# Attention masks of a transformer kernel: triangles in 64 by 64 corners, the rest in spare rows of the stacks

## The edit

The products with 64 rows of contraction that add the triangle now write only the two 64 by 64 corners on the diagonal of each 128 by 128 block: the four of a unit use the four quarters of the array, by rows and by columns, each with half as many columns as before and a quarter of the rows times columns. Everything else of the causal mask lies in spare rows: in the key stack a row that marks the key's block of 64, in the query stack NEG where the query's block lies ahead of it. The cross masks keep one product per half of the array for the first 64 keys; the other 13 go through spare rows too. The spare-row copy to the stacks grows from 8 to 16 rows, and each cross layer gets its rows of the mask by the copy that cleared them before. The start gains a selection of rows by products of the identity, copies to SBUF on ScalarE, and copies to the stacks; the mask tables on VectorE shrink from 2.6 + 2.6 + 5.6 us to 3.0 + 3.0 us by the planner's costs. The costs in the planner change, the offsets (`SHIFT`) do not.

```diff
@@ steps: the planner's costs
-        return n * (t + 3) * P / 2400 + 0.015, 2 * n * (t + 1) * P * 1.04e-3 + 0.065
+        return n * ((t + 1) * P + HALF) / 2400 + 0.015, 2 * n * (t + 1) * P * 1.04e-3 + 0.065
-            pe, dve = unit(t, k) if n == 1 else (0.41, 0.71)
+            pe, dve = unit(t, k) if n == 1 else (0.25, 0.71)
-                pe = (0.33 if v < 2 else 0.44) if n == 1 else 0.65
+                pe = (0.255 if v < 2 else 0.28) if n == 1 else 0.44
-        before = [("scores", b, g, v) ...] if n == 2 else []
+        before = [("masks", 0, 1)] + [("scores", b, g, v) ...] if n == 2 else []
-            c += [(("masks", 0, k), [("dve", 2.6 if k < 2 else 5.6)], ...) for k in range(3)]
+            c += [(("masks", 0, k), [("dve", 3.0)], ...) for k in range(2)]
@@ the slots before the layers
-                 [(w, b, 0) for w in ("mean", "var") for b in range(B)])
+                 [("mean", b, 0) for b in range(B)] + [("rows", 0, i) for i in range(2)] + [("var", b, 0) for b in range(B)])
@@ SyncE
-            eng.dma_start(stack[MROW:P:MSTEP, :, :], src).then_inc(landed, 16)
+            if src.shape[0] == SPARE:
+                src = src.rearrange("x (o t) -> x o t", o=1).broadcast_to([SPARE, PAIRS, src.shape[1]])
+            eng.dma_start(stack[r:P:STEP, :, :], src).then_inc(landed, 16)
...
+            sp.wait_ge(s_copied, 2)
+            for b in range(B):
+                spare_rows(sp, KST[b], MROW, KROWS[:, :], s_rows)
+                spare_rows(sp, QST[b], MROW, FILL[:, :], q_landed[b])
...
-                    extra_rows(sp, QST[b], FILL[:, :], q_landed[b])
+                    rows = XROWS[0:SPARE, b * L:(b + 1) * L] if at[0] == 2 else FILL[:, :]
+                    spare_rows(sp, QST[b], MROW, rows, q_landed[b])
@@ max_scores (self, queries on the partitions)
-                for half in range(2):
+                for c in range(2):
+                    rows, o = slice(c * HALF, (c + 1) * HALF), keys - P + c * HALF
                     for a in range(2):
                         r = slice(a * HALF, (a + 1) * HALF)
-                        mm = pe.matmul(bank[:, :, keys - P:keys], IDH[r, half, :],
-                                       TRIQ[r, half:half + 1, :].broadcast_to([HALF, n, P]),
-                                       start=False, stop=(half == 1), skip_group_check=True)
+                        bank = slot[rows, a * 512:a * 512 + n * keys].rearrange("p (h k) -> p h k", k=keys)
+                        mm = pe.matmul(bank[:, :, o:o + HALF], IDB[r, own(a)], repeated(TRIQ[r, own(a)], n),
+                                       start=False, stop=True, skip_group_check=True)
@@ max_cross_scores
-                for half in range(2):
-                    for a in range(2):
-                        mm = pe.matmul(slot[...n * S], IDH[r, half, :], CBQ[r, half, ...].broadcast_to([HALF, n, S]),
-                                       start=False, stop=(half == 1), skip_group_check=True)
+                for a in range(2):
+                    mm = pe.matmul(bank[:, :, 0:HALF], CBK[r, b * L + t * P:b * L + (t + 1) * P],
+                                   repeated(IDB[r, own(a)], n), start=False, stop=True, skip_group_check=True)
@@ self_scores: as in max_scores, with TRIK; 128 columns of a block become 64 in each of four quarters
@@ cross_scores
-                for half in range(2):
-                    for a in range(2):
-                        mm = pe.matmul(slot[0:S, a * 512:(a + 1) * 512], IDH[r, half, 0:S],
-                                       CBK[r, half, b * L:(b + 1) * L], start=False, stop=(half == 1),
-                                       skip_group_check=True)
+                for a in range(2):
+                    mm = pe.matmul(slot[0:HALF, a * 512:(a + 1) * 512], IDB[r, own(a)], CBK[r, b * L:(b + 1) * L],
+                                   start=False, stop=True, skip_group_check=True)
@@ the start: a choice of rows on VectorE, two pieces "rows" of products on TensorE, their copies on ScalarE
+            pe.wait_ge(s_choice, N_CHOICE)
+            for i in range(2):
+                ...
+                    mm = pe.matmul(W.at(u, 0)[0:SPARE, k * 512:k * 512 + width],
+                                   AROWS[:, 2 * i + k, :, :].rearrange("p a d -> p (a d)"), of, start=True, stop=True)
```

More of the change, by code:

```diff
@@ L48 @@
 MSTEP = HALF // MROWS
+SPARE = P // STEP
 VW = 2 * HD
@@ L125, in steps @@
                   (("low", b, 2), [("dve", 1.06), ("sp", 1.8)], [("qc", b)])]
-        before = [("scores", b, g, v) for g in range(NG) for v in range(A_SLOTS)] if n == 2 else []
+        before = [("masks", 0, 1)] + [("scores", b, g, v) for g in range(NG) for v in range(A_SLOTS)] if n == 2 else []
         c.append((("fill", b, n), [("sp", 0.75)], before))
         if n == 2 and b == 0:
-            c += [(("masks", 0, k), [("dve", 2.6 if k < 2 else 5.6)], [("masks", 0, k - 1) if k else ("low", 0, 0, "dve")]) for k in range(3)]
+            c += [(("masks", 0, k), [("dve", 3.0)], [("masks", 0, k - 1) if k else ("low", 0, 0, "dve")]) for k in range(2)]
         stacked = [("high", b, 0), ("low", b, 0), ("high", b, 1), ("low", b, 1)] if n == 1 else \
-            [("high", b, 2), ("low", b, 2), ("kclow", 0), ("masks", 0, 2)]
+            [("high", b, 2), ("low", b, 2), ("kclow", 0), ("masks", 0, 1)]
         stacked.append(("fill", b, n))
@@ L502, in build @@
         ONESD = sb("ones_d", [P, P])
[L503 to L510, removed]
+        TRIQ = sb("tri_q", [P, P], BF16)
+        TRIK = sb("tri_k", [P, P], BF16)
+        CBK = sb("cross_bias_k", [P, B * L], BF16)
+        SEGC = sb("seg_cols", [P, B * NT], I32)
+        LASTC = sb("last_key_cols", [P, 3, B * NT])
         KIDX = sb("kidx", [P, 2, 2])
@@ L644, in build @@
         N_ZEROS = 2 * B + 3
-        N_FIRST, N_TABLES, N_HALVES = 16 * (B + 1), 16 * (1 + len(PERMUTED)), 32 * len(HALVED)
-        N_SEGS, N_CONST = 16 * (2 * len(HALVED_MASKS) + 3), 16 * len(TILES)
+        N_FIRST, N_TABLES, N_HALVES = 16 * (B + 1), 16 * (1 + len(PERMUTED)), 16 * len(TRIANGLES)
+        N_SEGS, N_CONST = 16 * 10, 16 * len(TILES)
         N_LATE = 16 * len(late)
-        N_MASK = 15
-        N_ONES = 16 * (B + 1)
+        N_MASK = 6
+        N_LAST = 3
+        N_ROWS = 16 * B
+        N_CHOICE = 9
         def m_count(b, l, n, p):
@@ L754, in do @@
                     sp.wait_ge(W.full(u, k), W.count(u, k))
-                    extra_rows(sp, QST[b], FILL[:, :], q_landed[b])
+                    if l == 0 and at[0] == 2:
+                        sp.wait_ge(s_mask, N_MASK)
+                        spare_rows(sp, QST[b], MROW + 1, XROWS[SPARE:, b * L:(b + 1) * L], q_landed[b])
+                    rows = XROWS[0:SPARE, b * L:(b + 1) * L] if at[0] == 2 else FILL[:, :]
+                    spare_rows(sp, QST[b], MROW, rows, q_landed[b])
                 elif s == "low" and at[0] != 1:
@@ L809, in _ @@
                 general(("mean", b, 0), 0, ONESD[:, :], XO[b][:, :])
+            pe.wait_ge(s_choice, N_CHOICE)
+            for i in range(2):
+                u = ("rows", 0, i)
+                pe.wait_ge(W.free(u, 0), W.count(u, 0))
+                of = IDB[:, 0:S]
+                if i == 0:
+                    of = IDB[:, 0:STEP].rearrange("p (m o) -> p m o", o=1).broadcast_to([P, STEP, HALF])
+                for k in range(2):
+                    width = L if i == 0 else S
+                    mm = pe.matmul(W.at(u, 0)[0:SPARE, k * 512:k * 512 + width],
+                                   AROWS[:, 2 * i + k, :, :].rearrange("p a d -> p (a d)"), of, start=True, stop=True)
+                mm.then_inc(W.full(u, 0), 1)
             for b in range(B):
@@ L883, in do, with own, repeated @@
                     mm.then_inc(W.full(piece, l), 1)
+            def own(a):
+                return slice(a * HALF, (a + 1) * HALF)
+            def repeated(table, n):
+                return table.rearrange("r (o k) -> r o k", o=1).broadcast_to([HALF, n, HALF])
             def max_scores(u, l):
@@ L966, in self_scores @@
                 n = len(blocks)
-                apart = blocks[-1][2] if n > 1 else 512
-                for half in range(2):
+                apart = blocks[-1][2]
+                for c in range(2):
+                    rows = slice(c * HALF, (c + 1) * HALF)
                     for a in range(2):
                         r = slice(a * HALF, (a + 1) * HALF)
-                        bank = slot[:, a * 512:(a + 1) * 512]
-                        tri = TRIK[r, half, :]
+                        o = a * 512 + c * HALF
                         if n == 1:
-                            diagonal = bank[:, 0:P]
+                            diagonal, tri = slot[rows, o:o + HALF], TRIK[r, own(a)]
                         else:
-                            diagonal = bank[:, 0:apart + P].rearrange("p (h k) -> p h k", k=P)[:, ::apart // P, :]
-                            tri = TRIK[r, half:half + 1, :].broadcast_to([HALF, n, P])
```

(77 more changed lines are left out.)

90 lines of the change are left out of this document (36 added, 54 removed).

## The computation

```python
def sdpa(q, k, v, bias):
    s = jnp.einsum('bhqd,bhkd->bhqk', q, k) * scale + bias
    return jnp.einsum('bhqk,bhkd->bhqd', jax.nn.softmax(s, axis=-1), v)
causal_bias = jnp.where(i[None, :] <= i[:, None], 0.0, NEG)[None, None]
allowed = (j <= seg_ids[:, :, None]) & (j > seg_ids[:, :, None] - 128)   # j < 77
cross_bias = jnp.where(allowed, 0.0, NEG)[:, None]
for l in range(4):
    q, k, v = ...                       # of rmsnorm(x, n1[l]); rope on q and k
    x = x + merge_heads(sdpa(q, k, v, causal_bias)) @ Wo[l].T + bo[l]
    qc, kc, vc = ...                    # qc of rmsnorm(x, n2[l]); kc, vc of the memory, 77 keys
    x = x + merge_heads(sdpa(qc, kc, vc, cross_bias)) @ Wo_c[l].T
    h3 = rmsnorm(x, n3[l])
    x = x + silu(h3 @ Wg[l].T) * (h3 @ Wu[l].T) @ Wd[l].T
```

## Baseline

| what | value |
|---|---|
| time, median of 3 runs | 884.28 us (882.12 to 885.02) |
| time of the profiled execution | 884.23 us |
| its span in the profile | 882.4 us |
| TensorE matmuls busy | 701.2 us, 79% |
| TensorE weight loads busy | 328.1 us, 37% |
| VectorE busy | 524.9 us, 59% |
| ScalarE busy | 407.1 us, 46% |
| GpSimd busy | 61.3 us, 7% |
| mean granted clock of TensorE | 0.917 of full speed |
| chain of waits, share by engine | TensorE 48%, VectorE 29%, ScalarE 8%, issue 6%, DMA 5% |

### Its profile

The page is one execution under the profiler, slowest core; times in us unless marked ns, Lnnn a source line. Parts: engine busy times, 40 slices in busy tenths (PEclk is TensorE's granted clock), DMA queues, the critical chain, the costliest instruction groups (busy, mean ns, idle before and its releaser), DMA issues.

```text
span 882.4 us, 13896 instructions
## 1 busy us (share of the span) xinstructions
PE 701.2 (79%) x5748; PEld 328.1 (37%) x5750; DVE 524.9 (59%) x858; ACT 407.1 (46%) x547; POOL 61.3 (7%) x107
## 2 busy tenths in 40 slices
PE   3677897876788969677889696878887859599997
PEld 1334442323344514233444242434442314254442
DVE  4899843456968434579674354897644564732412
ACT  2117486442365764334567553255674536332300
POOL 4102000010110000110100001110000000000000
PEclk9769999898999988989999898999998969799999
DMA  3604212021130130301302203021022000000000
GB/s 103 171 21 156 91 42 89 16 62 39 52 93 30 44 100 3 94 15 49 87 31 61 82 2 100 12 72 43 32 67 61 20 25 16 0 1 1 0 13 12
DMA packets 30973, 44.23 MB, mean 50 GB/s; under 512 B 7077, under 2 KB 22949, under 8 KB 30655
## 3 DMA queue, kind: packets, MB, share of 16 engines
q1 hardware_dynamic: 26558, 31.91, 12.0%
q0 software_dynamic: 4352, 11.44, 4.2%
HBM read 12.48 MB, written 0.52 MB: 15 GB/s over the span
## 4 chain that ended last, share of the span: by engine, by line
PE 48%; DVE 29%; ACT 8%; issue 6%; DMA 5%; SPq 4%; POOL 0%; another core or an unknown queue 0%; ACTq 0%; DVEq 0%; POOLq 0%
DVE mx L1476 15%; PE wide L1028 8%; PE wide L1133 6%; PE wide L805 5%; ACT prob L1205 4%; PE wide L873 3%; DMA qstack<-part 3%; PE wide L1141 3%; PE wide L874 3%; PE wide L1046 3%; SPq L672 3%; PE wide L964 2%; PE wide L881 2%; PE wide L824 2%; DMA sin_t<-in_sin 2%
## 5 line engine op out<-in xcount | busy, mean ns | idle before, releaser
L1476 DVE TENSOR_REDUCE mx<-wide 128x2 f32<-128x768 f32 (+4 forms) x240 | 234.6, 1032 | 96.7 <-PE wide L906 48.6
L1205 ACT ACTIVATE prob<-wide 128x1024 f32<-128x1024 f32 (+1 forms) x224 | 216.0, 1023 | 97.5 <-PE wide L978 61.0
L900 PE MATMUL wide<-kstack,qstack 64*128 64x512 bf16 (+3 forms) x512 | 69.8, 332 | 40.5 <-issue 18.4
L1028 PE MATMUL wide<-prob,va 128*32 128x512 f32 (+3 forms) x1024 | 75.5, 435 | 10.7 <-ACT prob L1205 4.8
L964 PE MATMUL wide<-qstack,kstack 64*128 64x384 bf16 (+3 forms) x512 | 64.1, 316 | 22.3 <-DVE mx L1476 20.3
L906 PE MATMUL wide<-tri_q,ident_halves 64*128 64x128 bf16 (+2 forms) x704 | 64.0, 264 | 0.0
L1209 ACT ACTIVATE oa<-wide 128x512 f32<-128x512 f32 x64 | 38.3, 600 | 53.0 <-PE wide L1028 52.8
L1169 ACT ACTIVATE ra<-wide,eps 128x512 f32<-128x512 f32 x34 | 23.2, 684 | 83.6 <-PE wide L805 59.9
L978 PE MATMUL wide<-tri_k,ident_halves 64*128 64x256 bf16 (+1 forms) x640 | 57.4, 259 | 0.0
L1133 PE MATMUL wide<-qstack,wv_t 128*128 128x512 f32 x128 | 56.0, 593 | 0.1
L1028 PEld LDWEIGHTS wide<-prob,va 128*32 128x32 f32 x1024 | 35.3, 109 | 48.8 <-issue 39.7
(11 more groups left out here) (196 smaller groups left out, 989.8 us busy)
## 6 DMA issues: line engine op xcount, KB each, us to landing
qstack<-part SPq DMA_DIRECT2D x96, 128.0 KB
kstack<-part POOLq DMA_DIRECT2D x48, 128.0 KB, 2.9
od<-oa SPq DMA_DIRECT2D x16, 256.0 KB, 2.4
on<-oa POOLq DMA_DIRECT2D x16, 256.0 KB, 2.7
w<-in_w SPq DMA_DIRECT2D x4, 832.0 KB, 4.8
wv_t<-in_wv SPq DMA_DIRECT2D x1, 2048.0 KB, 10.9
w<-in_w SPq DMA_DIRECT2D x4, 320.0 KB, 2.8
w<-in_w SPq DMA_DIRECT2D x4, 256.0 KB, 3.7
```

The costliest lines, as they stand in the source:

```text
L900: pe.matmul(slot[:, o:o + keys], QST[b][r, i0 + k, t * P:(t + 1) * P], KST[b][r, i0 + k, 0:keys], start=(k == 0), stop=False, skip_group_c ...
L1028: mm = pe.matmul(W.at(u, l)[32 * j:32 * j + 32, kt * P:L], operand, probs, start=(kt == 0), stop=(kt == NT - 1 or s == "cvalues"))
L1205: nc.scalar.activation(PR[0:rows, E.buffer(piece, l), :], W.at(piece, l)[0:rows, :], ACT.Exp, scale=SCALE).then_inc(W.free(piece, l), 1)
L1476: v.tensor_reduce(MX[b][:, p, t, :, i:i + n], banks.rearrange("p a (h k) -> p a h k", k=k), AX.X, ALU.max).then_inc(W.free(piece, l), 1)
```

## On the chip

Slower: a run takes 6.6% more time than it did.

The changed kernel takes 941.86 us (median, 938.83 to 945.38) against 883.2 us for the kernel before measured beside it: ratio 1.0664, 95% interval 1.0613 to 1.0716, so 59 us slower. The profiled execution took 944.24 us, its span is 942.4 us.

The account below looks back on a forecast made before the run. No engine was taken as full, with TensorE and its hand-overs leading except where VectorE ties in the maxima. 884 us less 22 for TensorE's saving plus 8 for the new order gave 870 us, range 850 to 892.

Parts of the forecast that it names:

- No engine is full, TensorE is the fullest: From 50 to about 690 us: TensorE fullest, 40.2 and 41.4 us of two 50 us stretches; VectorE ties where maxima are reduced.
- The four quarters run at once, 154,000 column steps go at 0.59 ns, so 90 us of TensorE's time: Mask products in self and cross maxima and scores: fewer column steps take 90 us off TensorE's 701 busy us.
- A quarter of TensorE's saving shows in the time, 22 us: Where TensorE leads the chain, a quarter of the 90 us saved shortens the kernel: 22 us.
- 8 us given back for the order: All engines' orders: new planner costs with offsets fitted to the old ones reshuffle them, costing 8 us.
- The start hides, 0 to 2 us: Start: added small copies hide behind first layer's loads and norms, 0 to 2 us; shorter VectorE mask tables give about that back.
- The final part stays: The part after about 690 us keeps its time.
- The way named to a slower end: Maxima collide with the other row's norms and rope on VectorE: 32 us lost against 22 won, 894 us; slower had 0.21.

## Afterwards

### Why the prediction was wrong

The prediction was 870 us (850 to 892) with faster at 0.72; measured were 942 us, 59 us slower.

**Main cause: the masks on 64x64 quarters of the array.** With the pieces in exactly the old order, the changed kernel takes 920.5 us with quarters and 881.3 us with the same mask columns on 64x128 halves: 39 us for the tile shape alone. In the new order the same swap is worth 37 us (941.9 to 905.2 us), and narrowing nothing but the identity in the kernel before costs 2.4%, 23 us. All score products use 64x128 halves, so each self-mask and cross-score unit goes to another shape and back. At full clock the step from the scores to their mask takes 0.32 us in place of 0.22 us, and the mask to what follows 0.16 us where 0.06 us is enough on halves: 0.48 us for a unit of one block, against 0.33 us before and 0.28 us with the halved columns on halves. At 1.2 GHz the same step grows from about 0.41 to 0.54 us. The weight loads of the self mask no longer run ahead: 47.1 us of idle time in front of them against 16.7 us. The Trainium skill says in "TensorEngine Tiling (Array Packing)", section Key Properties, that changing the tiling mode drains TensorE; the trace agrees in that there is a stop at each change, 0.10 us at full clock. Whether that time is the drain itself or the weight load that comes late, no run separates. Between the two kernels in old order TensorE's busy time differs by 84 us (754.2 and 670.4 us), the time by 39 us.

**Second cause: the order of the pieces, 21 to 24 us.** With the old order put back whole the changed kernel gains 21 us (941.9 to 920.5 us), its variant on halves 24 us (905.2 to 881.3 us). The planner's new costs for the score units make 10 to 15 us of it (three runs that changed them alone). The rest, 7 to 14 us, came with the plan's other new entries, the shorter mask stages and the links and landing cost of the spare-row copy, which no run tells apart. It lies in the first layer: the second row's maxima go ahead of the first row's scores, with ScalarE busy 3.3 us of the 20 us from 80 to 100 us where it had 8.5 us. With both causes undone the kernel takes 881.3 us against 883.1 us for the kernel before, so 39 and 21 us account for the whole loss. The new costs were also wrong for this kernel: 0.255 us for a unit of 512 keys that takes 0.48 us. Whether offsets fitted to the new costs would win this back wasn't tried.

Point by point:

- "No engine is full, TensorE is the fullest": right. The later layers took 173 to 174 us a layer before, and 182 to 186 us with 57 us more of TensorE work.
- "The four quarters run at once, 154,000 column steps go at 0.59 ns, so 90 us of TensorE's time": this is the step that failed. The steps did go, and the four products do start together, but the sum had no term for the change of shape between scores and masks; TensorE's busy time rose by 57 us. The 0.59 ns was too high as well: it is the slope between two mean durations, and 20 of the 64 products of 512 columns ran at the half clock, but only 71 of the 512 of 128 columns. At full clock they take 376 and 216 ns, 0.42 ns a step; start to start, 256 steps cost 0.11 us, 0.43 ns each.
- "A quarter of TensorE's saving shows in the time, 22 us": too high. With the shape kept and the old order, TensorE's busy time fell by 31 us (701.2 to 670.4 us) and the time by 2 to 3 us (881.3 against 883.1 us, ratio 0.9966). The step had no term for the clock. With the mask columns halved and all else alike the granted clock is 0.878 instead of 0.909, and 32 us less of TensorE work is worth 4 us (895.2 against 898.8 us), an eighth and not a quarter. How much of the missing part is the clock and how much work off the path isn't shown.
- "8 us given back for the order": the right sign and too small; it was 21 to 24 us.
- "The start hides, 0 to 2 us": right; the first product of the maxima comes at 41.2 us instead of 39.6 us, and with its masks on halves and the old order the changed kernel, whose maxima begin at 43.6 us, is no slower than the kernel before.
- "The final part stays": right, 141 us in both.
- The way named to a slower end, the new order and its waits with 894 us: a real part of the loss, but the smaller one. The larger, a price for using another shape of array between products, was no rival at all.

**The clock.** The mean granted clock fell from 0.917 to 0.841, that is from 147 us at 1.2 GHz (2 x 0.083 x 882) to 300 us. The longest stretch lies in the first layer. The clock fell at 38.1 us, while TensorE waited 6.4 us for a copy to the key stack, and stayed at the low level until 75.6 us, though from 41.2 us on TensorE was never idle for more than 0.9 us; VectorE is full there. The kernel before, then the changed one:

```profile
37.70:75.30 37.60, 27.21 (x284) 13.72 (x284) 36.73 (x52) 12.80 (x15) 4.79 (x7) 0.70 0.21 59
37.70:75.30 37.60, 28.24 (x240) 9.77 (x244) 36.91 (x53) 9.71 (x11) 5.53 (x9) 0.51 0.26 71
```

TensorE counts as busy for 28.2 of 37.6 us in the changed kernel, at a granted clock of 0.51, and for 27.2 us at 0.70 in the kernel before. The Trainium skill ("TensorE: Matmul & The Clock Gate", Part 1) says that the slow level is the default and activity releases it; the pair that differs in the mask columns alone agrees in direction (TensorE busy 706.9 us at 0.909, 674.6 us at 0.878). Halves and quarters in the same order do not, if activity is taken as busy time: 670.4 us at 0.890 on halves, 754.2 us at 0.842 on quarters. How much of the 39 us is the lower clock and how much the changes of shape themselves, no run separates. By the full-clock medians, quarters cost 0.20 us more than halves in each of 192 units, 0.16 us in 128, 0.12 us in 16 and 0.23 us in 64. That makes an estimate of 75 us of the 84 us of busy time, so most of the added work is there without the clock.

### What to carry to other kernels

Before products are narrowed to a smaller part of the array, look at the shape of their neighbours: here a short product between products of another shape cost 0.10 us on the way in and as much on the way out, more than its columns were worth. So keep one shape and save columns inside it, or try to group all products of the odd shape, which no run here did. When an order is planned from costs, time a kernel with the old plan first: what the change is worth and what the new order costs then come apart. Saved TensorE work that thins the stream can come back as a lower clock.

### What the runs showed of the hardware

- A change between 64x128 and 64x64 parts of the array (128 or 77 columns wide to 64): about 0.10 us at full clock and 0.11 to 0.16 us at half, seen at the step into the mask, and 0.10 us on the way back (0.16 against 0.06 us behind a mask of 64 columns). Where the shape stayed, nothing (cross maxima 0.14 and 0.15 us).
- Four 64x64 products on the four quarters do start together: they begin within 10 ns of one another at full clock, and a group with 64 columns each is over in 0.22 us. The same four on two halves are over in 0.22 us too, the second pair beginning 28 ns after the first.
- With only mask columns added (four products of 128 instead of 64 columns a unit, cross masks twice) the mean granted clock went from 0.878 to 0.909.
- The granted clock stayed at 0.5 from 38.1 to 75.6 us of the changed kernel, while TensorE's longest idle time from 41.2 us on was 0.9 us.
